# The last 42 FFN columns packed into one gate-and-up weight block and a down product of two matmuls, in a Mamba and mixture-of-experts block on one core

## What was changed

The weights are laid out anew: seven whole gate blocks, seven whole up blocks, one mixed block with the 42 remaining up columns in its rows 0 to 41 and the 42 remaining gate columns from 64 on, and then the eight down blocks, the last of which holds its 42 rows twice, from row 0 and from row 64. Chunk 3 of the eight is now the short one (`SHORT`). It has no gate of its own: `up` gives both, `silu` reads rows 64 to 105 of the up bank, and `product`, `high` and `low` work on 42 partitions; the low part goes to rows 64 to 105 of the buffer of the high part, so that one matmul against the doubled weight adds both. In the expert stage down runs three chunks behind gate and up, where it ran two behind, and gate and up wait for the low part of three chunks before. The order of the group loop is another on all four engines. The diff leaves out most of the new order of ScalarE and GpSimd.

```diff
--- before.py
+++ after.py
@@ -51,7 +51,12 @@
 FF = 938
 FC = 8
 FL = FF - (FC - 1) * P
+UP = (FC - 1) * P
+MIX = 2 * UP
+DOWN = MIX + P
 WC = 3 * FC * P
+HALF = P // 2
+SHORT = 3
 TILE = 512
 TR = TILE // P
 REGION = TOKENS + TILE
@@ -241,6 +246,13 @@
             b = where[kind]
             return PS[:, b if isinstance(b, int) else b[c % len(b)], :]
 
+        def part_of(c):
+
+            return c if c < SHORT else FC - 1 if c == SHORT else c - 1
+
+        def rows_of(c):
+            return FL if c == SHORT else P
+
         def product_in(where, c):
 
             return prod[:, c % 3, :] if where is NARROW else bank("up", where, c)
@@ -271,7 +283,7 @@
         CUT = FC // 2
         NFIRST = 3
         EARLY = 14
-        NRAW = 4
+        NRAW = 7
         MAX_TILES = TOKENS // TILE
         MAX_FIRST = 2 * TOKENS // TILE + E
 
@@ -290,12 +302,18 @@
 
                 gu = a["w_gu"][bass.ds(x, 1)].rearrange("o d f -> (o d) f")
                 dn = a["w_dn"][bass.ds(x, 1)].rearrange("o f d -> (o f) d")
-                last = FC - 1
-                sp.dma_start(stage[:, 0:FF], gu[:, 0:FF]).then_inc(s["raw_in"], 16)
-                sp.dma_start(stage[:, FC * P:FC * P + FF], gu[:, FF:2 * FF]).then_inc(s["raw_in"], 16)
-                sp.dma_start(stage[:, 2 * FC * P:2 * FC * P + last * P].rearrange("p (c d) -> p c d", d=P),
-                             dn[0:last * P, :].rearrange("(c p) d -> p c d", p=P)).then_inc(s["raw_in"], 16)
-                sp.dma_start(stage[0:FL, 2 * FC * P + last * P:WC], dn[last * P:FF, :]).then_inc(s["raw_in"], 16)
+                def piece(dst, src):
+                    sp.dma_start(dst, src).then_inc(s["raw_in"], 16)
+
+                end = DOWN + UP
+                piece(stage[:, 0:UP], gu[:, 0:UP])
+                piece(stage[:, UP:MIX], gu[:, FF:FF + UP])
+                piece(stage[:, MIX:MIX + FL], gu[:, FF + UP:2 * FF])
+                piece(stage[:, MIX + HALF:MIX + HALF + FL], gu[:, UP:FF])
+                piece(stage[:, DOWN:end].rearrange("p (c d) -> p c d", d=P),
+                      dn[0:UP, :].rearrange("(c p) d -> p c d", p=P))
+                piece(stage[0:FL, end:end + P], dn[UP:FF, :])
+                piece(stage[HALF:HALF + FL, end:end + P], dn[UP:FF, :])
 
             x_view = a["x"].rearrange("(c p) d -> p c d", p=P)
 
@@ -490,9 +508,8 @@
                 V.tensor_tensor(x, x, gated[:], ALU.add).then_inc(s["gated_free"], 1)
 
             V.memset(minus_half[:], -0.5)
-            V.memset(stage[:, FF:FC * P], 0.0)
-            V.memset(stage[:, FC * P + FF:2 * FC * P], 0.0)
-            V.memset(stage[:, (3 * FC - 1) * P:WC], 0.0).then_inc(s["stage_clear"], 1)
+            V.memset(stage[:, MIX:DOWN], 0.0)
+            V.memset(stage[:, DOWN + UP:WC], 0.0).then_inc(s["stage_clear"], 1)
             V.memset(gated[:], 0.0).then_inc(s["gated_free"], 1)
             V.memset(pad[:], 0.0).then_inc(s["setup_mem"], 1)
             V.memset(xcp[:, :, :, 0:TAPS - 1], 0.0)
...
@@ -606,36 +622,45 @@
                         pe.wait_ge(s["y_out"], I)
                     else:
                         pe.wait_ge(s["silu_done"], I * FC + c)
-                high_part(out, buf, c * P, xh[:], True)
+                w0 = part_of(c) * P
+                high_part(out, buf, w0, xh[:], True)
                 if low_ready is not None:
                     pe.wait_ge(*low_ready)
-                low_part(out, buf, c * P, xl[:], True).then_inc(s["gate_done"], 1)
+                low_part(out, buf, w0, xl[:], True).then_inc(s["gate_done"], 1)
 
             def up(buf, I, c, where):
                 out = bank("up", where, c)
                 if where is NARROW and c:
                     pe.wait_ge(s["prod_done"], I * FC + c)
-                high_part(out, buf, (FC + c) * P, xh[:], True)
-                low_part(out, buf, (FC + c) * P, xl[:], True).then_inc(s["up_done"], 1)
+                w0 = UP + part_of(c) * P
+                high_part(out, buf, w0, xh[:], True)
+                low_part(out, buf, w0, xl[:], True).then_inc(s["up_done"], 1)
 
             def gate_up(buf, I, c, where, low_ready=None):
-                gate(buf, I, c, where, low_ready)
+                if c != SHORT:
+                    gate(buf, I, c, where, low_ready)
                 up(buf, I, c, where)
 
             def down(buf, I, c, where):
                 pe.wait_ge(s["ah_ready"], I * FC + c + 1)
-                out, w0 = bank("down", where), (2 * FC + c) * P
-                high_part(out, buf, w0, ah[:, c % 3, :], c == 0)
+                out, w0 = bank("down", where), DOWN + part_of(c) * P
+                if c != SHORT:
+                    high_part(out, buf, w0, ah[:, c % 3, :], c == 0)
+                else:
+                    mm(out, w_lo[buf][0:FL, w0:w0 + P], ah[0:FL, c % 3, :], False, False)
                 if where is WIDE:
                     pe.wait_ge(s["al_ready"], I * FC + c + 1 - (FC - CUT) * (G - 1))
                 elif c < CUT:
                     pe.wait_ge(s["al_ready"], I * CUT + c + 1)
                 else:
                     pe.wait_ge(s["al_late"], I * (FC - CUT) + c - CUT + 1)
-                last = low_part(out, buf, w0, al[:, c % 3, :], c == FC - 1)
+                if c != SHORT:
+                    last = low_part(out, buf, w0, al[:, c % 3, :], c == FC - 1)
+                else:
+                    last = mm(out, w_hi[buf][0:HALF + FL, w0:w0 + P], ah[0:HALF + FL, c % 3, :], False, False)
                 if c == FC - 1:
                     last.then_inc(s["y_bank_done"], 1)
-                elif where is NARROW and c < FC - 3:
+                elif c < FC - 3:
                     last.then_inc(s["down_done"], 1)
 
             def turn_result(I, where):
@@ -788,59 +813,59 @@
             def body(g, prev, head):
                 if prev:
                     route(g - 1)
+                if head:
+                    turn_x(g + 1, False, prev)
+                if prev:
                     gate(0, g - 1, 0, NARROW)
-                if head:
-                    turn_x(g + 1, False, prev)
-                if prev:
                     up(0, g - 1, 0, NARROW)
-                turn_factors(g)
-                if prev:
                     gate(0, g - 1, 1, NARROW)
                     up(0, g - 1, 1, NARROW)
+                turn_factors(g)
+                if prev:
                     gate(0, g - 1, 2, NARROW)
                 if head:
                     project_in(g + 1, 0, prev)
                 weigh(g)
                 if prev:
+                    up(0, g - 1, 2, NARROW)
                     count_picks(g - 1, COUNTS)
-                    gate(0, g - 1, 3, NARROW)
+                    up(0, g - 1, 3, NARROW)
                 mix(g, 0)
                 if prev:
-                    up(0, g - 1, 2, NARROW)
                     gate(0, g - 1, 4, NARROW)
                 if head:
                     project_in(g + 1, 1, prev)
-                if prev:
-                    up(0, g - 1, 3, NARROW)
+                mix(g, 1)
+                if prev:
                     gate(0, g - 1, 5, NARROW)
-                mix(g, 1)
+                if head:
+                    project_in(g + 1, 2, prev)
                 if prev:
                     down(0, g - 1, 0, NARROW)
                 if head:
-                    project_in(g + 1, 2, prev)
-                if prev:
+                    project_in(g + 1, 3, prev)
+                if prev:
+                    up(0, g - 1, 4, NARROW)
                     gate(0, g - 1, 6, NARROW)
-                if head:
-                    project_in(g + 1, 3, prev)
-                if prev:
-                    up(0, g - 1, 4, NARROW)
+                project_out(g, head)
+                if prev:
+                    gate(0, g - 1, 7, NARROW)
                     down(0, g - 1, 1, NARROW)
-                project_out(g, head)
+                    up(0, g - 1, 5, NARROW)
+                if head:
+                    project_x(g + 1)
                 if prev:
                     down(0, g - 1, 2, NARROW)
-                    up(0, g - 1, 5, NARROW)
-                    gate(0, g - 1, 7, NARROW)
-                if head:
-                    project_x(g + 1)
+                if head:
                     turn_xs(g + 1, False)
                 if prev:
-                    up(0, g - 1, 6, NARROW)
                     down(0, g - 1, 3, NARROW)
                     down(0, g - 1, 4, NARROW)
+                    up(0, g - 1, 6, NARROW)
+                if head:
+                    sum_spans(g + 1)
+                if prev:
                     up(0, g - 1, 7, NARROW)
-                if head:
-                    sum_spans(g + 1)
-                if prev:
                     down(0, g - 1, 5, NARROW)
                 turn_h2(g, head)
                 if head:
@@ -888,12 +913,15 @@
                 I = SHARED + i
                 pe.wait_ge(s["rh_ready"], i + 1)
                 for c in range(FC):
```

(151 more changed lines are left out.)

## The program it belongs to

```python
def _swiglu(x, gate_up, down):
    h = jnp.einsum('bsd,fd->bsf', x, gate_up)        # 2 * 938 columns
    g, u = jnp.split(h, 2, axis=-1)
    return jnp.einsum('bsi,di->bsd', jax.nn.silu(g) * u, down)
...
out = _swiglu(x, shared_gate_up, shared_down)
logits = jnp.einsum('bsd,ed->bse', x, gate_weight)
probs = jax.nn.softmax(logits.astype(jnp.float32), axis=-1)
top_p, sel = jax.lax.top_k(probs, TOPK)
...
for e in range(E):
    y = _swiglu(x, experts_gate_up[e], experts_down[e])
    out = out + cw[..., e:e + 1] * y
```

## The kernel as it stood

| | before |
|---|---|
| time, median of 3 (lowest to highest) | 813.05 us (809.44 to 813.42) |
| the profiled execution: its time; its span | 809.22 us; 807.4 us |
| TensorE busy | 689.7 us, 85% |
| VectorE busy | 571.8 us, 71% |
| ScalarE busy | 427.3 us, 53% |
| GpSimd busy | 368.6 us, 46% |
| chain that ended last | TensorE 60%, VectorE 21%, issue 7% |
| matmuls down, high activation x low weight | 216, which is 8 chunks x 27 tiles (8 groups, 19 expert tiles) |
| product, 128x512 out of PSUM (VectorE) | 699 ns |
| low part, 128x512 out of PSUM (VectorE) | 682 ns |
| silu of the gate (ScalarE) | 599 ns |
| high part, 128x512 out of PSUM (ScalarE) | 582 ns |

### Profiler output for the unedited kernel

One profiled execution on the slowest core, in us unless ns is written; L12 is line 12 of the kernel. 1 busy time (PEld: TensorE's weight loads), 2 busy tenths in 40 slices (PEclk: granted clock), 3 DMA queues, 4 the chain that ended last, 5 costly groups with the idle time before them and its releaser, 6 DMA issues.

```text
span 807.4 us, 11914 instructions
## 1 busy us (share of the span) xinstructions
PE 689.7 (85%) x3134; PEld 530.3 (66%) x3135; DVE 571.8 (71%) x1230; ACT 427.3 (53%) x822; POOL 368.6 (46%) x300
## 2 busy tenths in 40 slices
PE   4769988988898898887779998999989999999910
PEld 1556766666676666666558777877777787787710
DVE  4867979879887888987636665666656666666637
ACT  4457465575747558453435554555555555555510
POOL 1404554537355453727237281828145163822136
PEclk9577999899999989998989999999999999999965
DMA  8202000000000000000310403123003103110036
GB/s 261 73 1 92 27 18 23 13 26 26 26 26 26 17 10 29 24 26 28 98 61 1 125 19 117 40 89 116 26 14 120 43 3 111 39 33 23 28 122 199
DMA packets 38202, 44.37 MB, mean 55 GB/s; under 512 B 5334, under 2 KB 28880, under 8 KB 38184
## 3 DMA queue, kind: packets, MB, share of 16 engines
q1 hardware_dynamic: 33576, 35.69, 14.4%
q0 software_dynamic: 4608, 8.47, 3.2%
HBM read 31.42 MB, written 13.76 MB: 56 GB/s over the span
## 4 chain that ended last, share of the span: by engine, by line
PE 60%; DVE 21%; issue 7%; ACT 4%; POOL 3%; DMA 2%; SPq 1%; DVEq 1%; POOLq 0%; ACTq 0%
PE PS L587 56%; PE PS L590 4%; DVE acc L1226 2%; DVE delta L1247 1%; DVE X L1327 1%; DVE prod L1208 1%; DVE wd L1299 1%; DVE r L1375 1%; ACT L1033 1%; DVE oh L1378 1%; POOL w_lo L416 1%; DMA xin<-sorted_dram 1%; DVE stats_a L1193 1%; DVE nx_b L1325 1%; POOL w_hi L411 1%
## 5 line engine op out<-in xcount | busy, mean ns | idle before, releaser
L928 ACT ACTIVATE sg<-PS 128x512 f32<-128x512 f32 x216 | 129.4, 599 | 213.9 <-PE PS L587 213.1
L1208 DVE TENSOR_TENSOR PS<-PS,sg 128x512 f32<-128x512 f32 x160 | 111.8, 699 | 133.3 <-PE PS L587 133.3
L587 PE MATMUL PS<-xh,w_lo 128*128 128x512 f32 x432 | 188.4, 436 | 19.8 <-issue 11.4
L587 PE MATMUL PS<-xl,w_hi 128*128 128x512 f32 x432 | 173.0, 400 | 0.0
L587 PE MATMUL PS<-xh,w_hi 128*128 128x512 f32 x432 | 172.8, 400 | 0.0
L546 POOL DMA_INDIRECT result_dram<-y_rows,aux_d x80 | 78.1, 976 | 197.2 <-DVE y_rows L1578 161.8
L587 PEld LDWEIGHTS PS<-xh,w_lo 128*128 128x128 f32 x432 | 83.7, 194 | 50.1 <-issue 20.6
L481 POOL DMA_INDIRECT sorted_dram<-h,slot x64 | 71.5, 1118 | 92.4 <-DVE slot L1413 65.9
L1213 DVE TENSOR_TENSOR al<-PS,ah 128x512 fp32r<-128x512 f32 x160 | 109.1, 682 | 1.4
L935 ACT CAST ah<-PS 128x512 fp32r<-128x512 f32 x160 | 93.1, 582 | 7.7 <-DVE PS L1208 7.7
L587 PEld LDWEIGHTS PS<-xl,w_hi 128*128 128x128 f32 x432 | 83.6, 194 | 18.8
(11 more groups left out here) (222 smaller groups left out, 1127.4 us busy)
## 6 DMA issues: line engine op xcount, KB each, us to landing
stage<-in_w_gu SPq DMA_DIRECT2D x18, 469.0 KB
xin<-sorted_dram SPq DMA_DIRECT2D x20, 260.0 KB, 2.7
stage<-in_w_dn SPq DMA_DIRECT2D x9, 448.0 KB
tab<-mods_dram SPq DMA_DIRECT2D x8, 384.0 KB, 3.4
sorted_dram<-pad SPq DMA_DIRECT2D x8, 260.0 KB, 2.4
out<-X SPq DMA_DIRECT2D x4, 512.0 KB, 3.2
stage<-result_dram SPq DMA_DIRECT2D x3, 512.0 KB, 5.1
result_dram<-y_rows,aux_d POOLq DMA_INDIRECT x80, 2.2
```

The lines of the kernel that those rows point to most:

```text
L587: return nc.tensor.matmul(out, lhsT, rhs, start=start, stop=stop, **k)
L928: A.activation(sg[:, c % 3, :], bank("gate", where, c), ACT.Silu).then_inc(s["silu_done"], 1)
L1208: V.tensor_tensor(product_in(where, c), bank("up", where, c), sg[:, c % 3, :], ALU.mult).then_inc(s["prod_done"], 1)
```

## A guess before measuring

The prediction took TensorE to bound the expert stretch and neither TensorE nor VectorE to be full in the groups. Experts 15, last shared group 1 and groups 7 us summed to 23 us less, so 790 us, range 779 to 802.

## On the chip

New time over old: 0.967, so faster.

The changed kernel takes 782.37 us (median of 4, 781.73 to 785.8) against 811.25 us before (median of 4, 807.41 to 813.42); the ratio is 0.967, with a 95% interval of 0.964 to 0.971. In a later measurement the pair stood at 782.89 and 808.79 us, ratio 0.969 (0.965 to 0.973).

What follows compares the result with a forecast made beforehand.

Steps and rivals of the forecast that it cites:

- The experts: Expert stretch, TensorE-bound: 0.91 us a tile saved, 17 us over 19 tiles; after waits and give-back 15 us less.
- The rate of 0.227 us a matmul: Expert stretch: 27 matmuls take 6.12 us, 0.227 us each; four fewer a tile save 0.91 us.
- TensorE's new wait for the low part of three chunks before: Expert tiles: from the fourth chunk on, gate and up wait for it; costs 0.2 us a tile, 4 us.
- what down three chunks behind gives back at the tile's end: Expert tiles: down running three chunks behind regains about 0.1 us at each tile's end, 2 us.
- The groups: Group stretch, neither TensorE nor VectorE full: 1 us a group less, 7 us over seven.
- VectorE's work as fixed: Group stretch: VectorE's work stays, so the four matmuls are worth less than their 0.9 us.
- the four saved matmuls: Group stretch: four large matmuls fewer, worth less than their 0.9 us because VectorE's work stays.
- the order as a small addition: Group loop: products ahead of the router's pick fill some waits; with the saved matmuls, 1 us a group.
- The third product and the short up block: Group loop: the new order sets both between mT and the first mix, counted against the gain; no separate size.
- The last shared group: Last shared group: the matmuls taken away save 0.9 us there, added to the experts' 17 us.
- Loading the weights in seven pieces: Weight loading: seven pieces, like the later split of the first weights, lie behind other work: 0.
- The slow case: Group waits lengthen some 4 us a group, clock falling, and expert waits eat saved matmuls: about 825 us; slower by over 0.5%: 0.04.

## Review

### Why the prediction came out right in its sum and wrong in its parts

**The measured cause.** The kernel became 26 to 29 us faster (two measurements) because of the new order of the group loop. The kernel before with that order alone, without packed weights, took 783.5 us on the chip where the whole change took 782.9 and the kernel before 808.8. Packing added to the new order gave nothing that can be told from zero; packing with the old order (two places moved for the short chunk) took 819.3 us.

What the order does shows in the five group periods between the first and the sixth write of the gated shared result. A group takes 42.2 us with the order alone, not 46.5. For the same 471 instructions VectorE is busy 184.1 us in place of 198.6: fewer of its instructions that read two tiles of SBUF stand beside GpSimd's. The router's `pick`, with operations of 0.19 us that took up to 1.07, is one such place. TensorE no longer waits 2 us a group for mT, the matrix of the state-space mix, nor 1.5 us for dl_upto, made from the next group's step sizes. Less of the low clock follows: before, after the 2.0 us wait, the granted clock is 0.50 of full speed (the 1.2 of the two levels 1.2 and 2.4 GHz) from 224.7 to 226.2 us, and matmuls start 0.42 us apart; over the five periods the mean granted clock is 0.93 before and 0.96 with the order alone.

How much of the 4.4 us a group comes from which move is shown for one only. With just pick put back in its old place, the changed kernel took 791.3 us in place of 782.9, and a group 1.3 us more. That the rest comes from the same contention is argued from the traces.

**The experts, forecast at 15 us less: over-sized.** They gave 8.6 us in eighteen periods. The rate of 0.227 us a matmul was right. TensorE's new wait for the low part of three chunks before was put at 0.2 us a tile and was 0.35; what down three chunks behind gives back at the tile's end was put at 0.1 and was about 0.4. What was missed is the short down product: its two matmuls over 42 and 106 rows take 0.40 us more than their number says, so leaving out the third, worth 0.23, gained nothing there. With both over all 128 rows the 0.40 us vanished and a tile took 16.75 us in place of 17.17.

**The groups, forecast at 1 us each less, 7 in all: under-sized, and wrong in what gives it.** Five periods gave 13.6 us, and the stretch up to the first gated result 5.1 more. The forecast took VectorE's work as fixed, the four saved matmuls as worth something there and the order as a small addition. In fact VectorE's instructions stayed and its busy time fell by 11 us in the five periods; the order alone gives 4.4 us a group, and packing takes 1.6 of it back. The third product and the short up block stand ahead of the first mix, as the forecast said, but they cost less than the old wait for mT. In the group looked at TensorE waits 0.63 us for the ranks that pick makes and 0.57 for that product, and the mix then runs in 1.47 us where it took 2.58 behind the old wait.

**Where the packing loses in the groups.** In all three kernels one VectorE instruction of a chain is held by GpSimd's expansion c_exp in each of the five periods; they differ in which. The chain is delta (step sizes), then dl_upto, then dB. In the kernel before it is delta, 1.72 us on average and 0.15 with the order alone, and TensorE waited 1.5 us a group for dl_upto, which is made from it:

```profile
245.09 1.98 POOL L462 TENSOR_TENSOR c_exp<-dbc,small 128x1024 f32<-128x1024 f32 x1
245.36 1.73 DVE L1247 SCALAR_TENSOR_TENSOR delta<-dbc,sp 128x4 f32<-128x4 f32 x1 [0.60 <-ACT sp L976]
```

With order alone TensorE does not wait for dl_upto in the five periods; in the changed kernel it waits for it in each of them, 5.1 us in all. VectorE's and GpSimd's timeline in the changed kernel:

```profile
275.52 1.96 POOL L480 TENSOR_TENSOR c_exp<-dbc,small 128x1024 f32<-128x1024 f32 x1
...
275.62 1.95 DVE L1290 TENSOR_TENSOR dl_upto<-delta,small 128x64 f32<-128x64 f32 x1
...
277.49 1.30 DVE L1292 TENSOR_TENSOR dB<-delta,dbc 128x64 f32<-128x64 f32 x1
```

and with the order alone:

```profile
224.79 0.23 DVE L1253 TENSOR_TENSOR dl_upto<-delta,small 128x64 f32<-128x64 f32 x1
...
224.85 2.00 POOL L462 TENSOR_TENSOR c_exp<-dbc,small 128x1024 f32<-128x1024 f32 x1
224.94 1.99 DVE L1255 TENSOR_TENSOR dB<-delta,dbc 128x64 f32<-128x64 f32 x1
```

With the order alone dl_upto starts 0.06 us ahead of GpSimd's c_exp and takes 0.23 us; in the changed kernel it starts 0.10 us behind it and takes 1.95. TensorE needs dl_upto at once, and dB not. After that wait the clock is at its lower level again (0.50 from 279.8 to 283.3 us), and TensorE is busy 5.4 us more in the five periods than with the order alone, with 20 matmuls fewer. In the group loop the two kernels differ only by the packing, and each was traced twice with the same outcome; which part of the packing shifts dl_upto by that tenth of a microsecond was not tried. That the 1.6 us a group come from this wait and the clock behind it is argued from these rows.

**The last shared group, forecast at 0.9 us less: nothing.** The stretch that holds it, from the sixth gated result to the first expert tile's output, took 77.4 us against 77.3.

**Loading the weights in seven pieces, forecast at 0: nearly so.** SyncE's queue issues the pieces one after another, and the next expert's first tile stands behind them. Issues in the kernel before, then in the changed one:

```profile
446.01 0.34 SPq L294 DMA_DIRECT2D stage<-in_w_gu  x1
...
450.62 5.82 SPq L366 DMA_DIRECT2D xin<-sorted_dram  x2
```

```profile
427.39 1.89 SPq L306 DMA_DIRECT2D stage<-in_w_gu  x4
429.47 1.51 SPq L306 DMA_DIRECT2D stage<-in_w_dn  x3
433.45 4.67 SPq L384 DMA_DIRECT2D xin<-sorted_dram  x2
```

The tile is issued 6.06 us after the first piece in place of 4.61. TensorE's waits for such tiles (xin) in eighteen expert periods rose from 0.2 to 3.8 us, but the waits put down to issue fell from 9.7 to 5.4, so in sum nothing was lost. It eats into the next gain: with the short down product over all 128 rows, which makes a tile 0.4 us faster, the waits for xin were 7.3 us. No run loaded the packed weights in fewer pieces, so that the pieces cause these waits is not shown.

**The sum.** 790 us was forecast and 782.4 measured, inside the range. The gain was put at 23 us and is 28.9: 6 us too much for the experts and 1 for the last shared group, and about 12 too little for the groups and the stretch ahead of them, partly cancelled. That is luck: the order, which gave the gain, was a small term, and the packing, which the forecast built on, gave nothing in sum. The slow case, named at about 825 us, doesn't follow from its own terms: 4 us in each of seven groups and nothing from the experts make 813 + 28 = 841 us.

### What to carry to other kernels

Look at VectorE's short instructions for durations far above what their size needs, and see whether they end together with a GpSimd instruction: moving such a block in the order cost no work and gave 1.3 us a group for pick alone. Fewer matmuls in a stretch that waits on another engine can make it slower, as here (43.8 us a group with four fewer, 42.2 with all): a small shift changes which instruction meets which. Change one part at a time to see what gives the gain. When rows are left out of a matmul, look at the distance between starts: here a pair over part of the rows cost more than three over all of them.

### What the runs showed of the hardware

- A pair of matmuls over 42 and 106 rows among ones over 128 took steps of 0.31, 0.43 and 0.34 us, and 0.22 or 0.23 each when all had 128 rows. In the trace the weight loads of these two start with their matmuls (594.76 and 595.19 us), where that of the 128-row one before started 0.23 us ahead of its matmul. The Trainium skill says in "TensorE: Matmul & The Clock Gate", section "LDWEIGHTS (loading the stationary operand)", that a load takes the same time whatever its rows; the load's own 0.18 us agrees with 0.19 for full ones, but the time lost lies between the instructions.
- A VectorE operation on 64 elements a partition (dl_upto) took 0.23 or 1.95 us, by a difference of 0.16 us in when it started against a GpSimd one that reads SBUF.
- The executions of one kernel differ with the granted clock: with the order alone, 780.5 us at 0.942 and 789.2 us at 0.921 on one chip. The kernel before ran there in 807.6 to 813.8 us. What sets the clock of an execution was not seen.
